# Rebuilding the prologue of a two-layer graph kernel: loads, engine lists, weight order, spare products

**Profile.** The page is one execution under the profiler, slowest core; times in us unless marked ns, Lnnn a source line. Parts: engine busy times, 40 slices in busy tenths (PEclk is TensorE's granted clock), DMA queues, the critical chain, the costliest instruction groups (busy, mean ns, idle before and its releaser), DMA issues.

```text
span 459.6 us, 7872 instructions
## 1 busy us (share of the span) xinstructions
PE 417.5 (91%) x2608; PEld 353.5 (77%) x2608; DVE 354.8 (77%) x890; ACT 258.3 (56%) x526; POOL 156.1 (34%) x141
## 2 busy tenths in 40 slices
PE   1565769999999999999999999999999999999990
PEld 1564768789977898789877998789878997789580
DVE  1157958589886998789877998789778988699744
ACT  3215666175746676376736666467727574665533
POOL 1244004232453317231553236222643245331212
PEclk9965879999999999999999999999999999999996
DMA  7942019020571018210752038100842053000101
GB/s 247 329 178 69 1 34 342 15 69 1 201 235 47 24 53 293 105 58 0 260 174 68 0 123 291 65 23 0 306 127 68 0 197 122 0 0 1 46 0 46
DMA packets 37124, 48.50 MB, mean 106 GB/s; under 512 B 1520, under 2 KB 18416, under 8 KB 36976
## 3 DMA queue, kind: packets, MB, share of 16 engines
q1 hardware_dynamic: 37104, 48.25, 30.5%
HBM read 44.05 MB, written 4.19 MB: 105 GB/s over the span
## 4 chain that ended last, share of the span: by engine, by line
PE 82%; DVE 6%; issue 3%; ACT 3%; POOL 2%; DMA 1%; DVEq 0%; POOLq 0%; ACTq 0%; SPq 0%
PE ps L304 16%; PE ps L305 16%; PE ps L306 16%; PE ps L321 12%; PE ps L407 10%; PE ps L348 3%; PE ps L312 3%; PE ps L328 2%; PE ps L400 2%; PE ps L443 1%; PE ps L358 1%; DMA adjN<-in_adjN 1%; DVE w2l L1019 1%; POOL rstd L1077 1%; ACT xN L510 1%
## 5 line engine op out<-in xcount | busy, mean ns | idle before, releaser
L304 PE MATMUL ps<-sig_h,w2h 128*128 128x256 f32 x320 | 94.6, 296 | 1.5 <-DVE w2l L1019 1.5
L305 PE MATMUL ps<-sig_l,w2h 128*128 128x256 f32 x320 | 92.3, 289 | 0.0
L306 PE MATMUL ps<-sig_h,w2l 128*128 128x256 f32 x320 | 92.3, 288 | 0.0
L1077 POOL TENSOR_TENSOR rstd<-rstd,neg_half 128x4 f32<-128x4 f32 x32 | 47.4, 1480 | 90.4 <-DVE rstd L722 90.4
L321 PEld LDWEIGHTS ps<-yd,adjT 128*128 128x128 f32 x512 | 63.0, 204 | 10.3 <-issue 9.1
L321 PE MATMUL ps<-yd,adjT 128*128 128x128 f32 x512 | 63.4, 288 | 6.5 <-DVE yd L732 6.5
L304 PEld LDWEIGHTS ps<-sig_h,w2h 128*128 128x128 f32 x320 | 62.4, 195 | 4.4 <-issue 4.1
L305 PEld LDWEIGHTS ps<-sig_l,w2h 128*128 128x128 f32 x320 | 62.1, 194 | 0.3
L306 PEld LDWEIGHTS ps<-sig_h,w2l 128*128 128x128 f32 x320 | 62.2, 194 | 0.0
L510 ACT ACTIVATE xN<-xN,shift,rstd 128x128 f32<-128x128 f32 x64 | 26.4, 485 | 61.6 <-DVE shift L727 61.6
L407 PE MATMUL ps<-em,msg 128*128 128x512 f32 x128 | 57.4, 592 | 0.0
(11 more groups left out here) (129 smaller groups left out, 927.5 us busy)
## 6 DMA issues: line engine op xcount, KB each, us to landing
adjN<-in_adjN SPq DMA_DIRECT2D x16, 1024.0 KB, 5.5
adjT<-in_adjT SPq DMA_DIRECT2D x16, 1024.0 KB, 7.3
xT<-in_xT SPq DMA_DIRECT2D x16, 256.0 KB, 5.4
xN<-in_xN SPq DMA_DIRECT2D x16, 256.0 KB, 2.7
out<-mixed SPq DMA_DIRECT2D x16, 256.0 KB, 2.4
em<-in_w2T SPq DMA_DIRECT2D x1, 1088.0 KB, 12.0
gate_tiles<-in_staged SPq DMA_DIRECT2D x1, 640.0 KB, 10.4
first_weights<-in_first_weights SPq DMA_DIRECT2D x1, 128.0 KB, 2.1
```

What stands on the lines that cost most here:

```text
L304: nc.tensor.matmul(o, wh, parts[0], start=start, stop=False)
L305: nc.tensor.matmul(o, wh, parts[1], start=False, stop=False)
L306: return nc.tensor.matmul(o, wl, parts[0], start=False, stop=stop)
L1077: nc.gpsimd.tensor_tensor(out_, src, neg_half[:, 0:out_.shape[1]], ALU.pow).then_inc(done, 1)
```

**Old kernel.**

| | before |
|---|---|
| median of 3 runs | 460.45 us (460.17 to 461.42) |
| profiled execution | 461.43 us, span 459.6 us |
| PE / DVE / ACT / POOL busy | 417.5 / 354.8 / 258.3 / 156.1 us |
| PE busy, 90 to 142 us | 51.74 of 52.00 us |
| PE busy, tenths, first 6 slices of 11.5 us | 1 5 6 5 7 6 |
| granted clock of PE, same slices | 9 9 6 5 8 7 |
| DMA, GB/s, same slices | 247 329 178 69 1 34 |
| adjN, 1 MB: issue to landing | 5.5 us (median of 16) |
| adjT, 1 MB | 7.3 us (median of 16) |
| staged weights, 640 KB | 10.4 us |

**Task.**

```python
def L0(X, adj, W, b):
    adj_hat = adj + eye(N)
    d = sum(adj_hat, axis=-1) ** (-0.5)
    H = (d[..., :, None] * adj_hat * d[..., None, :]) @ X
    return relu(H @ W.T + b)

def L1(x, ...):                       # mask is the adjacency
    xc = transpose(x, (0, 2, 1))
    h = relu(bn(conv1d(xc, conv1_w, 0)))          # 1 tap
    h = bn(conv1d(h, conv2_w, 8))                 # 17 taps
    x_conv = transpose(relu(h + xc), (0, 2, 1))
    s = x @ w_se.T + b_se                         # 3 columns
    sq = sum(s * s, axis=-1)
    A = exp(-(sq[:, :, None] + sq[:, None, :] - 2 * s @ s.T)) * mask
    x_nmp = A @ relu(x @ w_msg.T + b_msg)
    gi = concat([x_conv, x_nmp]) @ w_ih.T + b_ih
    gh = x @ w_hh.T + b_hh
    r, z = sigmoid(gi_r + gh_r), sigmoid(gi_z + gh_z)
    n = tanh(gi_n + r * gh_n)
    return (1 - z) * n + z * x

x = layernorm(x + L0(x, adj, W, b))
x = layernorm(x + L1(x, adj, ...))
```

**Modification.** The first adjacency comes in two halves at the head of the queue, with a wait for each half in its degree sums. The taps and conv1's weight are loaded ahead of graph 1's transposed adjacency; the staged weights without conv1's come last, and the tiles that hold them move within `gate_tiles`. The lists of all engines for the prologue are reordered: the weight halves are split in another order, the gate weights' splits move into the first body, and the copy of B2's product and the far combination no longer wait for them. TensorE gets products of a zeroed tile into a bank that nothing reads: 9 before its first work, 6 and 5 later.

```diff
@@ -158,14 +158,16 @@
 
         w2, w2_a2, w2_b2 = tap_tiles(early, 0, TAPS), tap_tiles(early, TAPS, GT), tap_tiles(early, TAPS + GT, GT)
         early = gate_tiles[:].rearrange("p a s n -> p (a s n)")
-        staged = early[:, 0:10 * D]
-        wih = early[:, 0:6 * D].rearrange("p (k o) -> p k o", k=2)
-        whh, w1 = early[:, 6 * D:9 * D], early[:, 9 * D:10 * D]
-        w2_b1, w2_b3, w2_c2 = (tap_tiles(early, 10 + GT * i, GT) for i in range(3))
+        w2_b1, w2_b3 = (tap_tiles(early, GT * i, GT) for i in range(2))
+        w2_c2 = tap_tiles(early, 10, GT)
+        staged = early[:, 14 * D:24 * D]
+        wih = staged[:, 0:6 * D].rearrange("p (k o) -> p k o", k=2)
+        whh, w1 = staged[:, 6 * D:9 * D], staged[:, 9 * D:10 * D]
 
         ps = ctx.enter_context(nc.psum_tensor("ps", [P, 8, N], FP32))
 
         X1_BANK, MSG_BANK, Y1_BANK, ADJ_BANK, Y_BANK = (4, 5), (4, 5), (0, 2), (4, 5), (4, 5)
+        SPARE_BANK = 1
         CONV1_BANK, LAST_MSG_BANK, ROWS_BANK, GATHER_BANK = 6, 7, 6, (6, 7)
...
@@ -179,7 +181,8 @@
         fold_ok, fold_step = sem("fold_ok"), sem("fold_step")
         half_ok, fold_var, fold_pow = sem("half_ok"), sem("fold_var"), sem("fold_pow")
         halo_ok, rows_const = sem("halo_ok"), sem("rows_const")
-        adjN_in = sem("adjN_in")
+        adjN_in, adjN_half = sem("adjN_in"), sem("adjN_half")
+        w1_in, spare_ok = sem("w1_in"), sem("spare_ok")
         adjT_in = [sem(f"adjT_in{s}") for s in range(2)]
         xT_in = [sem(f"xT_in{s}") for s in range(2)]
...
@@ -212,12 +215,14 @@
         def tap_range(v, k):
             return v[:, FIRST_TILE[k]:FIRST_TILE[k] + GT, :]
 
-        weight_halves = [((w1h[:], w1l[:]), w1, 1.0),
-                         ((w2h[:, LAST_TAP:, :], w2l[:, LAST_TAP:, :]), w2[:, TAPS - 1:, :], 1.0)] + [
-            ((tap_range(w2h, k), tap_range(w2l, k)), *whole_taps[k]) for k in ORDER] + [
+        def tap_halves(k):
+            return ((tap_range(w2h, k), tap_range(w2l, k)), *whole_taps[k])
+
+        weight_halves = [((w2h[:, LAST_TAP:, :], w2l[:, LAST_TAP:, :]), w2[:, TAPS - 1:, :], 1.0), tap_halves("B2"),
+                         ((w1h[:], w1l[:]), w1, 1.0)] + [tap_halves(k) for k in ORDER[1:]] + [
             ((wihh[:], wihl[:]), wih, 1.0), ((whhh[:], whhl[:]), whh, 1.0)]
 
-        X1_WEIGHTS, CONV2_WEIGHTS, GATE_WEIGHTS = 1, 2 + len(ORDER), len(weight_halves)
+        X1_WEIGHTS, CONV2_WEIGHTS, GATE_WEIGHTS = 3, 2 + len(ORDER), len(weight_halves)
         PARTS = (("B2",), ("B1", "B3"), ("A2", "C2"), ("A1", "A3"), ("C1", "C3"))
         PART_BANK = (7, 1, 3, 1, 3)
 
...
@@ -275,21 +280,24 @@
                     store(pair - 1, 1)
 
 
+            half, g = NB // 2, t["adjN"][0:1].rearrange("a (b p) n -> p (a b) n", p=P)
+            sync.dma_start(adjN[:, 0:half, 0:N], g[:, 0:half]).then_inc(adjN_half, 16)
+            sync.dma_start(adjN[:, half:, 0:N], g[:, half:]).then_inc(adjN_in, 16)
             sync.dma_start(first_weights[:], t["first_weights"]).then_inc(first_in, 16)
-            load_degrees(0, 0, False)
             load_features(0, 0, False)
             load_edges(0, 0, False)
+            sync.dma_start(b0_rep[:], t["b0"].partition_broadcast(P)).then_inc(b0_in, 16)
+            sync.dma_start(columns[:], t["columns"]).then_inc(columns_in, 16)
+            load_nodes(0, 0, False)
+            load_degrees(0, 1, True)
             load_features(0, 1, False)
-            load_degrees(0, 1, True)
-            sync.dma_start(columns[:], t["columns"]).then_inc(columns_in, 16)
-            sync.dma_start(b0_rep[:], t["b0"].partition_broadcast(P)).then_inc(b0_in, 16)
-            load_nodes(0, 0, False)
+            sync.dma_start(w2, t["w2T"]).then_inc(taps_in, 16)
+            sync.dma_start(w1, t["staged"][:, 9 * D:]).then_inc(w1_in, 16)
             load_edges(0, 1, False)
-            sync.dma_start(staged, t["staged"]).then_inc(staged_in, 16)
+            load_nodes(0, 1, False)
+            sync.dma_start(staged[:, 0:9 * D], t["staged"][:, 0:9 * D]).then_inc(staged_in, 16)
             sync.dma_start(bias_rep[:, 0:D], t["bmsg"].partition_broadcast(P)).then_inc(bias_in, 16)
             sync.dma_start(bias_rep[:, D:MSG], t["bse"].rearrange("a b -> (a b)")[0:SE].partition_broadcast(P)).then_inc(bias_in, 16)
-            load_nodes(0, 1, False)
-            sync.dma_start(w2, t["w2T"]).then_inc(taps_in, 16)
             pair_loop(sync, body)
             for s in range(2):
                 store(PAIRS - 1, s)
...
                 mm.then_inc(l0_mm, 1)
+
+            def spare_products(n):
+
+                for _ in range(n):
+                    nc.tensor.matmul(bank(SPARE_BANK)[:, 0:2 * PT], gc[:, 0, 0, :], gc[:, 0].rearrange("p s i -> p (s i)"), start=True, stop=True)
 
...
-                    pe.wait_ge(w_lo, X1_WEIGHTS + 1 + sum(len(x) for x in PARTS[:part + 1]))
+                    pe.wait_ge(w_hi, 2 + sum(len(x) for x in PARTS[:part + 1]))
+                    pe.wait_ge(w_lo, 2 + sum(len(x) for x in PARTS[:part + 1]))
                 elif part in (1, 2):
...
@@ -484,18 +497,23 @@
                 gate(pair, par, 1, GATE_Z, first)
                 gates_n(pair, par, 1, first)
 
+            pe.wait_ge(spare_ok, 1)
+            spare_products(9)
             pe.wait_ge(first_in, 16)
-            for s in range(2):
-                first_layer_in(0, s)
-                first_layer_adj(0, s)
+            first_layer_in(0, 0)
+            first_layer_adj(0, 0)
+            first_layer_in(0, 1)
+            spare_products(6)
             transpose_x1(0, 0)
+            first_layer_adj(0, 1)
             pe.wait_ge(w_hi, X1_WEIGHTS)
             pe.wait_ge(w_lo, X1_WEIGHTS)
             pe.wait_ge(columns_in, 16)
             conv1(0, 0, 0, True)
+            messages(0, 0, 0)
+            spare_products(5)
             transpose_x1(0, 1)
             conv1(0, 0, 1, True)
-            messages(0, 0, 0)
             messages(0, 0, 1)
             pair_loop(pe, body)
             transpose_y1(PAIRS - 1, 0)
...
@@ -510,11 +528,16 @@
                     i = nc.scalar.activation(out_[:, b, :], src[:, b, :], ACT.Identity, bias=sh[:, b:b + 1], scale=rs[:, b:b + 1])
                 return i
 
-            def degree(pair, s):
-
-                act.wait_ge(adjN_in, (pair * 2 + (s + 1)) * 16)
+            def degree(pair, s, halves=False):
+
                 act.wait_ge(half_ok, 1)
+                if halves:
+                    act.wait_ge(adjN_half, 16)
+                else:
+                    act.wait_ge(adjN_in, (pair * 2 + (s + 1)) * 16)
                 for b in range(NB):
+                    if halves and b == NB // 2:
+                        act.wait_ge(adjN_in, 16)
                     i = nc.scalar.activation(adjN[:, b, :], adjN[:, b, :], ACT.Copy, accum_out=deg[s][:, b:b + 1])
                 i.then_inc(deg_ok, 1)
 
...
@@ -565,9 +588,7 @@
 
             def b2_copy(pair, first):
                 act.wait_ge(c2_mm, of_pair(pair, 0, 5))
-                if first:
-                    act.wait_ge(w_lo, GATE_WEIGHTS)
-                else:
+                if not first:
                     act.wait_ge(y1_ok, after(pair - 1, 0))
                 nc.scalar.activation(b2_out, bank(PART_BANK[0])[:, 0:2 * PT].rearrange("p (s t) -> p s t", s=2), ACT.Identity,
                                      bias=bn_fac[:, 3:4], scale=bn_fac[:, 2:3]).then_inc(b2_out_ok, 1)
...
@@ -595,7 +616,9 @@
 
             def exps(pair, s, first):
                 act.wait_ge(dist_mm, NB * after(pair, s))
-                if not first:
+                if first:
+                    act.wait_ge(w_lo, CONV2_WEIGHTS)
+                else:
                     act.wait_ge(nm_mm, after(pair - 1, s))
                 nc.scalar.activation(em[s].rearrange("p a b -> p (a b)"), ps[:, 4:8, :].rearrange("p a b -> p (a b)"),
                                      ACT.Exp, scale=2.0).then_inc(exp_ok, 1)
@@ -642,6 +665,9 @@
                 if not first:
                     out_norm(pair - 1, 0, False)
                     out_norm(pair - 1, 1, False)
+                if first:
+                    act.wait_ge(staged_in, 16)
+                    weights_hi(CONV2_WEIGHTS, GATE_WEIGHTS)
                 conv2_out(pair, 0, first)
                 conv2_out(pair, 1, first)
                 gather_out(pair, 0)
...
@@ -672,33 +698,38 @@
                     mixed_hi(pair + 1, 0, False)
                     mixed_hi(pair + 1, 1, False)
 
-            degree(0, 0)
+            degree(0, 0, True)
             degree(0, 1)
-
-            act.wait_ge(staged_in, 16)
-            weights_hi(0, X1_WEIGHTS)
+            act.wait_ge(taps_in, 16)
+            weights_hi(0, 1)
             x1_norm(0, 0)
             x1_out(0, 0, 0, False)
+            act.wait_ge(taps_step, 3)
+            weights_hi(1, 2)
+            act.wait_ge(w1_in, 16)
+            weights_hi(2, 3)
+            act.wait_ge(near_taps, 1)
+            weights_hi(3, 4)
+            act.wait_ge(near_taps, 2)
```

(93 more changed lines are left out.)

**Predicted.** The prediction took the prologue to be bound by TensorE's waits for VectorE, ScalarE and loads. A gain of 8.0 us at the first distance product gave 460.4 - 8.0 = 452.4 us, range 447.5 to 456.5.

**After the run.** Change in run time: -2.3%.

The changed kernel took 449.4 us (median of 4, 448.6 to 451.32) against 460.31 us (460.08 to 461.42) for the kernel before. The ratio is 0.9765, with a 95% interval of 0.9744 to 0.9785. The gain is 10.9 us. The profiled execution took 448.64 us, and its span is 446.8 us against 459.6. The two traces lie 12.8 us apart and the medians 10.9, because the traced execution of the kernel before was the slowest of its four (461.42 us) and that of the changed kernel one of its two fastest.

What follows compares the result with a forecast made beforehand.

Steps and rivals of the forecast that it cites:

- What bounds the prologue: Prologue: TensorE waits for VectorE, ScalarE and loads; the change can move only this, not the pair loop.
- The copy of B2's product: Between conv2 and distance product: copy waits only for signals, not about 3 us weight splits and 1.5 us gate weights.
- GpSimd's order: Prologue: GpSimd makes graph 0's own term before graph 1's degrees; it ended at 20.87 us and VectorE's eviction waited for it.
- the term that I left out: Spare products on TensorE: counted as nothing, as was the clock of 0.50 in 60 to 66 us.
- the step that failed first: Graph 1's aggregation in the prologue: start at 24 to 25 us, end at 29 to 31, no earlier than before.
- Conv2 and the distance product: End of prologue: conv2 at about 45 to 46 us instead of 49.4, distance at about 53 instead of 61.03.
- The sum: Whole kernel: 460.4 - 8.0 = 452.4 us, with nothing for the clock or spare products.
- What follows: After the first distance product: every later step of that body follows its gain of 8 us.
- TensorE does not idle after it: After the first distance product: TensorE has no idle time, so later steps keep the gain of 8 us.
- The way to slower: Prologue: lists wait for taps, graph 1's transposed adjacency lands at 28 us, conv2 near 52, about 463 us; slower: 0.06.

**Why the prediction was right on the direction and short on the size.**

The main cause of the 10.9 us is that work which nothing needed yet no longer stands in front of work that TensorE waits for. With loads and lists changed and the spare products left out, the kernel took 453.3 us, so this order of work is 7.0 of the 10.9 us; the spare products, a second cause, are the other 3.9. The part of it that was tested by itself, both ways, is the gate weights' split. Moving that split alone, from ahead of the copy of B2's product into the first body, took the kernel before from 460.3 to 455.9 us. Putting it back into the changed kernel cost 5.0 us by the medians (1.8 to 6.5 by the interval) and brought a 2.37 us wait of ScalarE on VectorE back.

The rest adds up from kernels in which each step is laid over the one before, by medians:

| kernel | us | step |
|---|---|---|
| before | 460.3 | |
| with the gate weights' split deferred | 455.9 | -4.4 |
| and the new loads | 457.6 | +1.7 |
| and all new lists and weight order (the change without spare products) | 453.3 | -4.3 |
| and the spare products (the whole change) | 449.4 | -3.9 |

The steps belong to this order of laying them on. Which of the new lists brings the 4.3 us was not tested.

- **What bounds the prologue.** I said that TensorE waits there for VectorE, ScalarE and loads. That was right: VectorE waited for 18.1 us in the stretch from 20 to 50 us before the change and for 4.7 us after it (sums of its waits), and its busy time over the kernel hardly moved (354.8 and 356.8 us).
- **The copy of B2's product.** I said that the copy would wait for signals only, and not for 3 us of weight splits and 1.5 us of gate weights. That was right. With the deferral alone the stretch from conv2's start to the first distance product went from 11.63 to 7.31 us, with the whole change to 6.33 us. I had forecast 7 to 8.
- **GpSimd's order.** I said that graph 0's own term would come ahead of graph 1's degrees. It did, at 12.55 us instead of 20.87. The swap alone, on top of the deferral, was worth 1.5 us by the medians, with intervals that overlap. It was held up because the bias landed at 17.2 us; only the new loads bring the bias early, and without the new lists they cost 1.7 us.
- **The spare products: the term that I left out.** I counted nothing for them. Without them the changed kernel took 453.3 us, 3.9 us more. The traces show 2 us of it: graph 0's aggregation took 6.69 us instead of 3.81, and its norm stands ahead of graph 1's dinv, so VectorE went on 2.0 us later. On the old lists with the deferral the same kind of products were worth nothing (456.1 against 455.9 us), because VectorE there waited for GpSimd's own terms. So their worth came with the new lists.
- **What the products do to the clock.** Graph 1's aggregation took 6.70 us before the change, at a mean granted clock of 0.55 and behind an idle time of 4.77 us. It took 3.79 us after it, at 1.00 and behind spare products and a transpose. The Trainium skill, "TensorE: Matmul & The Clock Gate", "What's actually happening", says that "the default state is throttled, and activity releases the throttle". These two traces agree, but others show that the products alone do not decide it. On the old lists the same product took 5.44 us behind ten of them and a wait of 2.21 us. With no spare products and the swap in GpSimd's list it took 3.84 us behind a wait of 2.67 us. For graph 0's aggregation the granted clock reads 1.00 both with the spare products (3.81 us) and without (6.69 us), so there the clock is not shown to be the reason.
- **Graph 1's aggregation: the step that failed first.** I forecast its start at 24 to 25 us and its end at 29 to 31. It ran from 22.85 to 26.64 us. Most of both misses comes with the spare products. Without them the product ran from 24.06 to 28.86 us, and VectorE evicted it at 30.23 us, much as forecast. The taps landed 10.8 us after their issue and not 12.0, and held ScalarE for only 0.76 us.
- **Conv2 and the distance product.** I forecast 45 to 46 us and about 53 us. They came at 42.36 and 48.69 us, so the gain at the distance product was 12.3 us and not 8.0. About 2 us of the difference come with the spare products: without them conv2 came at 44.44 us and the distance product at 50.76. The rest is that both stretches behind graph 1's eviction were shorter than I thought: 14.1 us to conv2 and 6.3 us from there, where the middles of my forecasts lie 15.5 and 7.5 us apart.
- **The sum.** I took 8.0 us for the order of work and nothing for the spare products. The medians give 7.0 and 3.9. The two errors are of opposite sign, which is luck for the total.
- **What follows.** I said that every later step follows the distance product. That held: in the traces 12.3 us there, 13.2 us at pair 1's aggregation and 12.8 us in the span. The medians give 10.9, as the traced execution of before took 1.1 us more than its median and that of the changed kernel 0.8 us less. But "TensorE does not idle after it" missed. Deferring the gate weights put them behind pair 1's degree sums, and those behind adjN. TensorE idled for 1.30 us ahead of that aggregation. It cost little beside the 4.4 us.
- **The way to slower.** It needed graph 1's transposed adjacency to land at 28 us. That load took 12.6 us from its issue at 10.16 us and landed at 22.8 us, just as its product began.

The medians give the spare products 3.9 us, and the two traced executions differ by 2.0. The traced execution without them was the fastest of six and the only one with the mean granted clock of the change (0.982 against 0.981 to 0.982). The other five had 0.966 to 0.970. So the larger difference goes with a lower clock; where in the kernel those five lost it is open, as they have no trace.

**What to carry to other kernels.**

In a prologue, look at what each engine does while it waits and at what stands in its list ahead of the first thing that the busiest engine needs. Work that is only needed later belongs into those waits or behind that thing. Expect such moves to be worth something only together: here, beside the deferral, the loads alone lost 1.7 us and the spare products alone brought nothing, but on the new lists the products brought 3.9 us. A trace is one execution: compare its time with the median before you price a step from it. Before crediting a faster product, ask which engine its consumer would be waiting for then.

**What the runs showed that was not expected.**

VectorE's work in the filled gap ran slower than where it stood before. These tap sums took 0.68, 0.68 and 0.69 us in the kernel before. From the timeline of VectorE and GpSimd after the change:

```profile
20.84 1.15 DVE L1042 TENSOR_TENSOR gate_tiles<-em 128x512 f32<-128x512 f32 x1
21.39 1.50 POOL L1124 TENSOR_TENSOR far<-yd,dinv 128x512 f32<-128x512 f32 x1
21.91 1.52 DVE L1046 TENSOR_TENSOR em<-em 128x512 f32<-128x512 f32 x1
...
22.96 1.51 POOL L1126 TENSOR_TENSOR far<-far,b_rep 128x512 f32<-128x512 f32 x1
...
23.47 1.55 DVE L1048 TENSOR_TENSOR em<-em,gate_tiles 128x512 f32<-128x512 f32 x1
...
24.43 1.73 POOL L1147 TENSOR_TENSOR gate_tiles<-em 128x512 f32<-128x512 f32 x1
...
24.95 1.37 DVE L1053 SCALAR_TENSOR_TENSOR w2l<-em,w2h 128x128 fp32r<-128x128 f32 x1
```

With GpSimd at work the three sums took 4.22 us instead of 2.05 us, and a 128x128 split took 1.37 us where one without GpSimd beside it takes 0.28 us (conv1's, at 27.44 us). GpSimd's own operations grew too, from 1.04 to 1.50 us for the same product (L1124 at 10.26 and at 21.39 us). VectorE lost 3.3 us to it and evicted graph 1's product at 28.24 us, 1.6 us after its end, and the chain of work that ended last runs along VectorE's list from 20.23 to 29.36 us, so part of that was on the path. The Trainium skill, "SBUF — State Buffer", "SBUF: two separate sides", says that an operation of VectorE with two SBUF inputs and one of GpSimd that reads SBUF take the shared port pair as an exclusive lock, and the loser blocks. That agrees with these rows; no run here moved GpSimd's work away to test it.
